# A selective scan's weighted sum: one unit in four weighed by ScalarE and added by GpSimd

## The diff under test

A unit v of the weighted sum is "aside" where `v % 4 == (v // 4 + 1) % 4`, which is 16 of a chunk's 64 units, four for each token tile. VectorE skips these. ScalarE weighs them out of PSUM, the first of each token tile straight into a second sum `acc2`, the others into one buffer `part`, and GpSimd adds `part` to `acc2`. In place of turning `acc` alone, TensorE multiplies `acc` and `acc2` by the identity and accumulates both in PSUM. The buffer `el` now shares the memory of `eF`, with two waits for it.

```diff
-TURN_LAG, SUM_LAG, KEEP_LAG = 6, 7, 1
+TURN_LAG, SUM_LAG, ADD_LAG, KEEP_LAG = 6, 7, 8, 1
+def aside(v):
+    return v % CT == (v // CT + 1) % CT
...
+        acc2 = sb("acc2", [P, CT, DI])
+        part = sb("part", [P, DI])
...
-        el = sb("el", [P, CH])
+        el = eF
...
+            def add_aside(v, c):                                  # GpSimd
+                if v < 0:
+                    v, c = v + UNITS, c - 1
+                if aside(v) and v not in FIRST_ASIDE:
+                    t = v % CT
+                    pool.wait_ge(s_aside, c * ASIDE + ASIDE_UPTO[v])
+                    g.tensor_tensor(acc2[:, t, :], acc2[:, t, :], part[:, :], ALU.add).then_inc(s_added, 1)
...
                 for u in range(UNITS):
                     if u + INPUT_AHEAD < UNITS or has_front:
                         input_of_scan(u + INPUT_AHEAD, c, q)
+                    if u >= ADD_LAG or has_back:
+                        add_aside(u - ADD_LAG, c)
...
+            def weigh_aside(v, c, q):                             # ScalarE
+                if v < 0:
+                    v, c, q = v + UNITS, c - 1, 1 - q
+                if not aside(v):
+                    return
+                n, t = v // CT, v % CT
+                act.wait_ge(s_ht, c * UNITS + v + 1)
+                if v in FIRST_ASIDE:
+                    wait(act, s_yT, (c - 1) * CT + t + 1)
+                    to = acc2[:, t, :]
+                else:
+                    wait(act, s_added, c * ADDED + ADDED_UPTO[v] - 1)
+                    to = part[:, :]
+                a.activation(to, pH[v % HT_BANKS][:, :], ACT.Copy, scale=C[:, q, t, n:n + 1]).then_inc(s_aside, 1)
...
                 for u in range(UNITS):
                     if u + DECAY_AHEAD < UNITS or has_front:
                         decay(u + DECAY_AHEAD, c, q)
+                    if u >= SUM_LAG or has_back:
+                        weigh_aside(u - SUM_LAG, c, q)
...
-                        pe.wait_ge(s_acc, UNITS * (c + 1) - CT + t + 1)
+                        v = UNITS - CT + t
+                        pe.wait_ge(s_acc, MAIN * c + MAIN_UPTO[v])
+                        pe.wait_ge(s_added, ADDED * c + ADDED_UPTO[v])
...
                         for b in range(EB):
-                            last = t_.transpose(pY[b][:, t * P:(t + 1) * P], acc[:, t, b * P:(b + 1) * P], ident)
+                            t_.matmul(pY[b][:, t * P:(t + 1) * P], acc[:, t, b * P:(b + 1) * P], ident, start=True, stop=False)
+                            last = t_.matmul(pY[b][:, t * P:(t + 1) * P], acc2[:, t, b * P:(b + 1) * P], ident, start=False, stop=True)
...
             def weigh(v, c, q):                                   # VectorE
-                n, t, q, V = of(c, q, v)
-                dve.wait_ge(s_ht, V + 1)
+                if v < 0:
+                    v, c, q = v + UNITS, c - 1, 1 - q
+                if aside(v):
+                    return
+                n, t = v // CT, v % CT
+                dve.wait_ge(s_ht, c * UNITS + v + 1)
```

More of the change, by code:

```diff
@@ L790 @@
 FFN_WEIGHTS = {"fg_w": [P, DC, F], "fu_w": [P, DC, F], "fd_w": [P, FB - 1, D], "fd_last": [F_LAST, D]}
+def aside(v):
+    return v % CT == (v // CT + 1) % CT
+MAIN_UPTO = [sum(not aside(i) for i in range(v + 1)) for v in range(UNITS)]
+ASIDE_UPTO = [sum(aside(i) for i in range(v + 1)) for v in range(UNITS)]
+MAIN, ASIDE = MAIN_UPTO[-1], ASIDE_UPTO[-1]
+FIRST_MAIN = [next(v for v in range(t, UNITS, CT) if not aside(v)) for t in range(CT)]
+FIRST_ASIDE = [next(v for v in range(t, UNITS, CT) if aside(v)) for t in range(CT)]
+ADDED_UPTO = [sum(aside(i) and i not in FIRST_ASIDE for i in range(v + 1)) for v in range(UNITS)]
+ADDED = ADDED_UPTO[-1]
 def mamba(nc, src, dst, b_rows, w, ffn, const, s_weights):
@@ L928, in mamba @@
         s_acc = sem("acc")
+        s_aside = sem("aside")
+        s_added = sem("added")
         block = ctx.enter_context(nc.Block())
@@ L1079, in _ @@
             chunks(pool, slots)
+            for u in range(ADD_LAG):
+                add_aside(UNITS - ADD_LAG + u, CHUNKS - 1)
             for u in range(UNITS):
@@ L1120, in front @@
                         wait(act, s_z, n)
+                        wait(act, s_log, c * EB)
                         a.activation(eF[:, :], front_bank(1, b, alone)[:, :], ACT.Exp, scale=-1.0).then_inc(s_eF, 1)
@@ L1142, in front @@
                         wait(act, s_log, n)
+                        act.wait_ge(s_z, EB * (c + 1))
                         a.activation(el[:, :], ea[:, :], ACT.Ln, bias=1.0).then_inc(s_el, 1)
@@ L1215, in _ @@
             chunks(act, slots)
+            for u in range(SUM_LAG):
+                weigh_aside(UNITS - SUM_LAG + u, CHUNKS - 1, 1)
             for u in range(UNITS):
@@ L1334, in states @@
                 pe.wait_ge(s_scan, V - t + EB)
-                wait(pe, s_acc, V - HT_BANKS + 1)
+                w0, c0 = (v - HT_BANKS) % UNITS, c if v >= HT_BANKS else c - 1
+                if not isinstance(c0, int) or c0 >= 0:
+                    if aside(w0):
+                        pe.wait_ge(s_aside, c0 * ASIDE + ASIDE_UPTO[w0])
+                    else:
+                        pe.wait_ge(s_acc, c0 * MAIN + MAIN_UPTO[w0])
                 turn(pH[v % HT_BANKS], [h[:, n % H_BUFS, k, t * P:(t + 1) * P] for k in range(EB)]).then_inc(s_ht, 1)
@@ L1458, in weigh @@
             def weigh(v, c, q):
-                n, t, q, V = of(c, q, v)
-                dve.wait_ge(s_ht, V + 1)
+                if v < 0:
[4 more added lines that the diff above has]
+                dve.wait_ge(s_ht, c * UNITS + v + 1)
                 C_n = C[:, q, t, n:n + 1]
-                if n == 0:
-                    if not isinstance(c, int) or c > 0:
-                        dve.wait_ge(s_yT, (c - 1) * CT + t + 1)
+                if v in FIRST_MAIN:
+                    wait(dve, s_yT, (c - 1) * CT + t + 1)
                     v_.tensor_scalar(acc[:, t, :], pH[v % HT_BANKS][:, :], C_n, None, ALU.mult).then_inc(s_acc, 1)
                 else:
-                    dve.wait_ge(s_acc, V - CT + 1)
+                    before = next(w for w in range(v - CT, -1, -CT) if not aside(w))
+                    dve.wait_ge(s_acc, c * MAIN + MAIN_UPTO[before])
                     v_.scalar_tensor_tensor(acc[:, t, :], pH[v % HT_BANKS][:, :], C_n, acc[:, t, :],
```

## The program it belongs to

```python
def selective_scan(z, dt_w, dt_b, x_proj_w, A_log, Dp):
    dt = jax.nn.softplus(jnp.einsum('bld,ed->ble', z, dt_w) + dt_b)
    BC = jnp.einsum('bld,nd->bln', z, x_proj_w)
    Bm, Cm = (BC[..., :D_STATE], BC[..., D_STATE:])
    A = -jnp.exp(A_log)
    dA = jnp.exp(dt[..., None] * A)
    dBz = (dt * z)[..., None] * Bm[:, :, None, :]
    ...
    _, h = jax.lax.associative_scan(combine, (dA, dBz), axis=1)
    y = jnp.einsum('bldn,bln->bld', h, Cm) + z * Dp
    return y
```

## Where the time went without the edit

| | before |
|---|---|
| median of three executions | 2642.31 us |
| the profiled execution | 2639.98 us |
| its span in the trace | 2638.2 us |
| granted clock of TensorE, mean | 0.921 |
| TensorE busy | 2214.9 us (84%) |
| VectorE busy | 1511.2 us (57%) |
| ScalarE busy | 938.1 us (36%) |
| GpSimd busy | 1334.9 us (51%) |

### One profiled run, no edit

One profiled execution on the slowest core, in us unless ns is written; L12 is line 12 of the kernel. 1 busy time (PEld: TensorE's weight loads), 2 busy tenths in 40 slices (PEclk: granted clock), 3 DMA queues, 4 the chain that ended last, 5 costly groups with the idle time before them and its releaser, 6 DMA issues. The chain is left out here.

```text
span 2638.2 us, 31926 instructions
## 1 busy us (share of the span) xinstructions
PE 2214.9 (84%) x8476; PEld 1358.1 (51%) x8477; DVE 1511.2 (57%) x2256; ACT 938.1 (36%) x1775; POOL 1334.9 (51%) x1098
## 2 busy tenths in 40 slices
PE   7698999999557686877878786876768899999998
PEld 5355666666233444544454544444536465666665
DVE  5211222222189999999999999999724312222222
ACT  3110221112255464655656464655332111111121
POOL 1071444444157777686867677686301352444443
PEclk8899999999779698999979898997988899999999
DMA  6923222222211111111111111011029622222222
GB/s 159 92 97 125 44 44 44 45 45 43 59 38 34 36 41 45 37 33 48 34 49 33 41 41 45 29 48 33 29 69 123 124 73 67 44 46 44 45 44 34
DMA packets 113434, 145.22 MB, mean 55 GB/s; under 512 B 32800, under 2 KB 88800, under 8 KB 110880
## 3 DMA queue, kind: packets, MB, share of 16 engines
q1 hardware_dynamic: 62880, 105.61, 12.9%
q0 software_dynamic: 31360, 37.38, 8.8%
q10 hardware_dynamic: 19072, 0.82, 3.4%
HBM read 103.12 MB, written 40.65 MB: 54 GB/s over the span
## 5 line engine op out<-in xcount | busy, mean ns | idle before, releaser
L1063 POOL TENSOR_TENSOR b_dB<-b_dtz,b_Bn 128x512 f32<-128x512 f32 x512 | 673.0, 1320 | 319.4 <-DVE b_h L1455 257.8
L1455 DVE TENSOR_TENSOR_SCAN b_h<-b_dA,b_state,b_dB 128x512 f32<-128x512 f32 x512 | 651.5, 1273 | 10.7 <-ACT b_dA L1192 5.2
L1225 PE MATMUL b_pH<-const,b_h 128*128 128x128 f32 x2048 | 356.3, 305 | 272.4 <-DVE b_acc L1470 217.3
L1192 ACT ACTIVATE b_dA<-b_dt,b_negA 128x512 f32<-128x512 f32 x512 | 352.1, 689 | 428.7 <-DVE b_h L1455 424.4
L1225 PEld LDWEIGHTS b_pH<-const,b_h 128*128 128x128 f32 x2048 | 258.7, 155 | 456.1 <-issue 201.5
L1470 DVE SCALAR_TENSOR_TENSOR b_acc<-b_pH,b_C,b_acc 128x512 f32<-128x512 f32 x480 | 351.1, 732 | 20.5 <-PE b_pH L1225 20.2
L343 POOL DMA_INDIRECT x<-a_ys,a_slot_ids x71 | 112.4, 1584 | 154.9 <-DVE a_ys L736 140.3
L343 POOL DMA_INDIRECT out<-c_ys,c_slot_ids x71 | 112.4, 1582 | 155.0 <-DVE c_ys L736 140.5
L707 DVE TENSOR_TENSOR c_hs<-c_sg,c_pU 128x512 f32<-128x512 f32 x71 | 48.8, 687 | 240.5 <-PE c_pU L484 240.5
L707 DVE TENSOR_TENSOR a_hs<-a_sg,a_pU 128x512 f32<-128x512 f32 x71 | 48.8, 687 | 239.2 <-PE a_pU L484 239.2
L484 PE MATMUL a_pG<-Wa,a_xT 128*128 x284 | 138.9, 612 | 0.8 <-DVE a_xT L701 0.6
(11 more groups left out here) (267 smaller groups left out, 3585.4 us busy)
## 6 DMA issues: line engine op xcount, KB each, us to landing
b_Bn<-b_rows SPq DMA_DIRECT2D x128, 256.0 KB, 3.3
Wa<-moe SPq DMA_DIRECT2D x9, 1536.0 KB, 7.4
Wc<-moe SPq DMA_DIRECT2D x9, 1536.0 KB, 7.5
a_x_all<-x SPq DMA_DIRECT2D x16, 256.0 KB, 2.9
normed_a<-a_xnb SPq DMA_DIRECT2D x16, 256.0 KB, 2.4
x<-a_ys SPq DMA_DIRECT2D x16, 256.0 KB, 2.3
b_xf<-x SPq DMA_DIRECT2D x8, 512.0 KB, 3.9
b_xb<-x SPq DMA_DIRECT2D x8, 512.0 KB, 4.0
```

Of the source, the lines that this page charges most:

```text
L1063: g.tensor_tensor(dB[:, u % B_BUFS, :], dtz[:, q, k, :], Bn[:, n % 2, :], ALU.mult).then_inc(s_dB, 1)
L1192: a.activation(dA[u % A_BANKS][:, :], dt[:, q, k, :], ACT.Exp, scale=negA[:, k * N + n:k * N + n + 1]).then_inc(s_dA, 1)
L1225: last = t_.transpose(bank[:, i * P:(i + 1) * P], part, ident)
L1455: v_.tensor_tensor_scan(h[:, n % H_BUFS, k, :], dA[u % A_BANKS][:, :], dB[:, u % B_BUFS, :], initial=state[:, n, k:k + 1], op0=ALU.mult, o ...
```

## A guess before measuring

VectorE was taken to set the pace mid-scan. Of 10.4 us a chunk, about 4 us remain in each of seven chunks and some 7 in the last: 35 us gained, giving 2,608 us, range 2,573 to 2,640.

## Measured

The kernel now needs 0.88% more time.

The changed kernel takes 2668.22 us (median of four executions, 2666.27 to 2669.5); the kernel before, timed beside it, 2645.19 us. The ratio is 1.0088, with a 95% interval of 1.0067 to 1.011: it is slower by 0.9%.

The account below looks back on a forecast made before the run.

Parts of the forecast that it names:

- The gain: VectorE in the scan: 16 of a chunk's 64 weighings at 0.65 us go, 10.4 us a chunk, 83 us in eight chunks.
- ScalarE's evictions: ScalarE in the scan: receives 16 evictions of about 0.6 us a chunk; nothing taken off the gain for their time.
- The doubled turning: TensorE at the chunk's start: turning two sums takes 1 us a chunk off the gain.
- the softplus part: Third of a chunk where GpSimd makes the next softplus: adds bring 5 to 6 us against 4 us slack; no gain there.
- the neighbouring units: Where two units set aside adjoin, the one buffer makes ScalarE wait for GpSimd's add before its next decay: 2 us off.
- a way to the other side: ScalarE waits before the decays; each of 128 units costs VectorE 0.8 us, about 2,660 us in all; slower: chance 0.12.

## Review

### Why the prediction was wrong

The main cause of the slowdown is GpSimd's adds. With them left out alone the kernel took 2,615 us instead of 2,668: a middle chunk goes from 151.0 to 143.3 us, and the kernel from 0.9% slower than before (ratio 1.0088) to 1.4% faster (0.986). The prediction went wrong because the gain that had to pay for them was smaller than it assumed, and two costs were larger. Put together from runs that add one part of the change at a time, the mean of the third to the seventh chunk is:

| what the kernel does | mean chunk | step |
|---|---|---|
| before: VectorE weighs all 64 units | 147.5 us | |
| 16 weighings left out | 141.5 us | -6.0 |
| and ScalarE evicts those 16 tiles | 140.6 us | -0.9 |
| and TensorE turns two sums in one | 143.3 us | +2.7 |
| and GpSimd adds, with two buffers between | 147.4 us | +4.1 |
| the change: GpSimd adds, with one buffer | 151.0 us | +3.6 |

The ratios of whole executions give the same order (0.981, 0.977, 0.986, 1.000, 1.009); only the step of -0.9 us is within their intervals. The steps also depend on the order: with the adds in place, leaving out the second sum's turning shortened a chunk by 0.7 us, not 2.7.

The prediction's terms, one by one:

- The gain was put at 16 weighings of 0.65 us, 10.4 us a chunk, as if VectorE alone set the pace. This step failed by most. With the weighings left out and nothing put in their place VectorE's busy time fell by 10.0 us, but a chunk became only 6.0 us shorter (with a turning that already left 32 matmul records a chunk in place of 16, at a price that no run shows by itself), and 6.9 us with ScalarE's evictions. Most of the rest became waiting for TensorE's turned tiles (2.5 us a chunk before, 5.8 us then): TensorE stood close behind a VectorE that was 97% busy. An idle time of 7.6 us in 550 us says who waits now, not how far behind the next engine stands.
- ScalarE's evictions were taken as free, and they are: 141.5 us without, 140.6 us with them.
- The doubled turning was put at 1 us a chunk; without the adds it costs 2.7 us. The number of matmul records shows that it is more than doubled: the kernel has 384 more, 48 a chunk, so the turning went from 16 to 64, not to 32. A product with the identity leaves two records where the transpose left one.
- GpSimd was expected to take back 3.4 us of gain in the softplus part and the neighbouring units 2 us: 5.4 us. The adds cost 7.7 us. Of these 3.6 us hang on the single buffer: with a second one the kernel took 2,652 us, against 2,651 us of the kernel before beside it. The mechanism was named (ScalarE in order, the add before the next decay), but 2 us a chunk is less than half of one such wait: in the softplus part, where GpSimd is busy 47 of 49 us, an add starts 5.2 us after its tile is ready, and VectorE then stands idle for 4.98 us.
- The other 4.1 us of the adds were in no term: with two buffers VectorE's same 801 instructions of five chunks take 14.8 us longer than without the adds (3.0 us a chunk), since some of them run longer beside GpSimd's, and the rest is a little more waiting for decays and `dB`.

So the sum expected 10.4 - 3.4 - 2 - 1 = 4 us a chunk gained, and the runs give 6.0 + 0.9 - 2.7 - 4.1 - 3.6 = 3.5 us lost. Of the 7.5 us between the two the gain accounts for 3.5 us (6.9 in place of 10.4), the adds for 2.3 us (7.7 in place of 5.4) and the turning for 1.7 us. None of the three alone turns the sign: with one of them at its measured size, the sum would still have shown a gain of 0.5 to 2.3 us.

The prediction also named a way to the other side: ScalarE held up ahead of the decays, each unit set aside costing VectorE 0.8 us, 2,660 us in all. That time follows only if the saving of 0.65 us is still taken off, 128 x 0.15 = 19 us; read as it stands, 0.8 us in place of the saving would be 102 us. The mechanism is there, but it is less than half of the adds' cost (3.6 of 7.7 us), and it is not spread over the 128 units: of the 41.8 us that VectorE waits for decays in five chunks, 25.1 us stand at unit 53 of a chunk's 64, in the softplus part. Another 10.5 us, at unit 20, have nothing to do with the adds: without them they are 10.3 us.

What stays open: setting aside the other diagonal, where no two units are neighbours, cleared most of the waits for decays and still left the kernel 0.3% slower than before (1.0033), with later tiles from TensorE instead. Why they come later is not shown.

### What to carry to other kernels

Before work is moved off the busiest engine, leave it out altogether and time that: here about 2% was to be had, not the 3% that the busy time promised. A hand-over through one buffer ties an engine that works in order to the longest queue of the receiver; if other engines live on what comes next in the sender's queue, give the hand-over two buffers, or put it behind the urgent work (this was not tried here). Look at the receiver's load in its busiest stretch, not over the whole stage: with the change GpSimd was 76% busy over 200 us and 96% where it mattered.

### What the runs showed of the hardware

VectorE and GpSimd slow each other. The four normalisations of a chunk's rows (128x256), in the groups by line of the kernel before and of the changed one, 1100 to 1650 us:

```profile
L1378 DVE TENSOR_SCALAR b_hrow<-b_xf,b_mv,b_rstd 128x256 f32<-128x256 f32 x16 | 7.6, 536 | 0.0
```

```profile
L1446 DVE TENSOR_SCALAR b_hrow<-b_xf,b_mv,b_rstd 128x256 f32<-128x256 f32 x16 | 16.9, 1113 | 0.0
```

Over the whole scan of the changed kernel, the six during which GpSimd did nothing took 406 ns on the mean, the 19 during which it worked throughout 1,046 ns. The timeline shows them in step with GpSimd's instructions:

```profile
1183.46 4.22 DVE L1446 TENSOR_SCALAR b_hrow<-b_xf,b_mv,b_rstd 128x256 f32<-128x256 f32 x4
```

```profile
1183.67 1.31 POOL L1094 TENSOR_TENSOR b_acc<-b_acc,b_part 128x512 f32<-128x512 f32 x1
1184.94 1.32 POOL L1085 TENSOR_TENSOR b_dB<-b_dtz,b_Bn 128x512 f32<-128x512 f32 x1
1186.22 1.31 POOL L1094 TENSOR_TENSOR b_acc<-b_acc,b_part 128x512 f32<-128x512 f32 x1
```

Four of VectorE's instructions take 4.22 us beside three of GpSimd's: the first takes 0.40 us, and each of the others ends 0.15 us after one of GpSimd's. In the kernel before, with GpSimd waiting for the recurrence during 1.1 us of that time, four took 1.90 us. It goes the other way too: in the softplus part, a 128x512 product of GpSimd that starts in the same moment as a VectorE product of two SBUF tiles takes 1.80 us (at 1289.37 us, for one), and its median is 1.26 us. The Trainium skill, page "SBUF — State Buffer", section "Who interferes with whom", says that VectorE and GpSimd share one pair of ports, that it is locked for a whole instruction, and that `tensor_scalar` is among the VectorE operations that can take it; the trace agrees, with 1,046 against 406 ns. Which mode VectorE ran in, no run here shows.

The granted clock of TensorE does not explain the difference: it was 0.92 in the five chunks before and after. In the other runs it lay between 0.89 (the changed kernel without the second sum's turning) and 0.94. It does go with the time: of 28 executions of the kernel before, the four at 0.911 or 0.912 on the mean took 2,655 to 2,662 us, the other 24, at 0.916 to 0.920, 2,645 to 2,656 us. A step of 10 us, about 1 us a chunk, can't be told from this; the 53 us of the adds can.
